# The softmax statistics of two quantised attention blocks: scores computed twice and summed by TensorE

### What is the reference?

```python
def fq_sym(x):   # one step for the whole tensor, all batches
    delta = jnp.maximum(jnp.max(jnp.abs(x)), 1e-08) / 127
    return jnp.clip(jnp.round(x / delta), -128, 127) * delta
def fq_zero(x):
    delta = jnp.maximum(jnp.max(x), 1e-08) / 255
    return jnp.clip(jnp.round(x / delta), 0.0, 255) * delta
def attention(x, ctx, Wq, Wk, Wv, Wo, bo, heads):
    q, k, v = fq_sym(x @ Wq), fq_sym(ctx @ Wk), fq_sym(ctx @ Wv)
    ...                                   # split into heads
    w = softmax(einsum('bhnd,bhmd->bhnm', q, k) * dh ** -0.5)
    w = fq_zero(w)                        # needs the largest weight of all
    return einsum('bhnm,bhmd->bhnd', w, v) ... @ Wo + bo
```

### What was edited?

Both statistics stages are rewritten. A first pass still computes each pair's scores with queries on the partitions, into two units; VectorE takes the negated row maxima and nothing else of them. GpSimd splits these into three bfloat16 parts beside the query integers, TensorE turns those rows (`shifted`), and nine steps later a second pass computes the scores minus their maxima with the keys on the partitions. ScalarE does one exp for each unit (in self-attention one head and 512 columns; in cross-attention two heads, or one) into SBUF, in float32. TensorE then sums over the keys: float32 matmuls with a block of ones, four heads in four column groups, all batches accumulated in one bank. At the end VectorE takes the minimum of that bank and TensorE turns it back. The largest over the partitions comes from a transpose, a VectorE reduction and a matmul with ones (`SharedMaxima`). The first batch's integers are made by VectorE, three context products move into the projection stage, and in the apply stage VectorE splits only the first batch's shifts, GpSimd the rest. The exp table is loaded right behind the logarithm.

```diff
+class SharedMaxima:
+    def __init__(self, P, count, turned_bank, shared_bank):
+        self.P, self.count = P, count
+        self.turned_rows = P.G.psum[0:count, turned_bank * 512:turned_bank * 512 + 128]
+        self.shared = P.G.psum[:, shared_bank * 512:shared_bank * 512 + count]
+        self.largest, self.diagonal = P.sb("largest", [count, 1]), P.sb("diagonal", [count, count])
+        self.turned, self.found, self.spread, self.ready = (
+            P.event(n, 1).sem for n in ("largest_turned", "largest_found", "largest_spread", "largest_shared"))
+    def tensor_turn(self, pe, columns):
+        self.P.nc.tensor.transpose(self.turned_rows, columns, self.P.G.ident[:, :]).then_inc(self.turned, 1)
+    def vector_find(self, v):
+        nc, n = self.P.nc, self.count
+        v.wait_ge(self.turned, 1)
+        nc.vector.tensor_reduce(self.largest[:, :], self.turned_rows, AX.X, ALU.max).then_inc(self.found, 1)
+        v.wait_ge(self.found, 1)
+        nc.vector.tensor_scalar(self.diagonal[:, :], self.P.G.ident[0:n, 0:n], self.largest[:, 0:1], None, ALU.mult) \
+            .then_inc(self.spread, 1)
+    def tensor_share(self, pe):
+        pe.wait_ge(self.spread, 1)
+        self.P.nc.tensor.matmul(self.shared, self.P.G.ones_rows[0:self.count, :], self.diagonal[:, :],
+                                start=True, stop=True).then_inc(self.ready, 1)
...
+def score_scales(nc, v, step, done, S, shared):
+    nc.vector.tensor_scalar(S[:, DELTA:DELTA + 3], shared, 1e-8, 1.0 / Q_LEVELS,
                             ALU.max, ALU.mult).then_inc(step, 1)
...
+                for c in range(EARLY_CONTEXT):
+                    project_context(nc, G, G.psum[:, c * 512:(c + 1) * 512], c // 2, c % 2).then_inc(context_ready, 1)
+                pe.wait_ge(*maxima_ready.at(0, 1))
+                shared.tensor_turn(pe, S[:, AMAX:AMAX + 3])
+                pe.wait_ge(made.sem, 3)
+                shared.tensor_share(pe)
...
+def statistics_phase(nc, G, name, own_kv):
...
+        scores_of = lambda n: G.psum[:, n % 2 * 1024:(n % 2 + 1) * 1024] \
             .rearrange("p (a t k) -> p a t k", a=2, t=HALVES)[:, :, :, 0:keys]
+        exp_bank = lambda m: G.psum[:, 2048 + m % 2 * 512:2048 + (m % 2 + 1) * 512]
+        GROUP = B // 2
+        sum_rows = lambda i: G.psum[:, 3072 + i // GROUP * N:3072 + (i // GROUP + 1) * N]
+        sum_bank = G.psum[:, 3072:3584]
+        turn_bank = G.psum[:, 3584:4096]
+        start_bank = lambda c: G.psum[:, 2048 + c * 512:2048 + (c + 1) * 512]
+        as_bf16 = lambda bank: bank.bitcast(BF16)
...
+        shifted = P.sb("shifted", [128, 2, QT, N], BF16)
...
+        E = P.sb("E", [128, E_UNITS, 512])
+        USED = GROUP * QT
+        ones = P.sb("ones", [128, USED, SLOT])
...
-            return t[:, i * HALVES:(i + 1) * HALVES, 2 * p:2 * p + 2].rearrange("p t h -> p h t")
+            units = [[(h, k) for k in range(KT)] for h in range(HEADS)]
+            unit_step = [h // 2 for h in range(HEADS)]
+        else:
+            units = [[(4 * j + r, 0), (4 * j + 4 + r, 0)] for j in (0, 2) for r in range(PER_TILE)]
+            units += [[(4 * (QT - 1) + r, 0)] for r in range(PER_TILE)]
+            unit_step = list(range(8)) + [8, 8, 9, 9]
+        U, QUADS = len(units), len(units) // 4
...
+            for p, js in zip((6, 10, 12), SHIFT_TILES):
+                turns.setdefault(i * PAIRS + p, []).append((i, "shifted", js))
+        if own_kv:
+            free = [0, 1, 2, 3] + list(range(81, 90))
+            for n, c in zip(free, range(EARLY_CONTEXT, 2 * B)):
+                turns.setdefault(n, []).append((c // 2, "ctx", (c % 2,)))
...
+                def split_maxima(i, group):
+                    js = SHIFT_TILES[group]
+                    h0, h1 = js[0] * PER_TILE, (js[-1] + 1) * PER_TILE
+                    done = 4 * (i * len(SHIFT_TILES) + group)
+                    slots = G.q_int[:, i * HALVES * PADDED:(i + 1) * HALVES * PADDED] \
+                        .rearrange("p (t h s) -> p t h s", t=HALVES, s=SLOT)
+                    g.wait_ge(max_ready, i * PAIRS + h1 // 2)
+                    left = G.max_all[:, i * HALVES:(i + 1) * HALVES, h0:h1]
+                    for n in range(SHIFTS):
+                        last = nc.gpsimd.tensor_copy(slots[:, :, h0:h1, DH + n], left)
+                        if n < SHIFTS - 1:
+                            last.then_inc(split, 1)
+                            g.wait_ge(split, done + 2 * n + 1)
+                            rest = remainder[:, n, :, h0:h1]
+                            nc.gpsimd.tensor_tensor(rest, left, slots[:, :, h0:h1, DH + n], ALU.subtract) \
+                                .then_inc(split, 1)
+                            g.wait_ge(split, done + 2 * n + 2)
+                            left = rest
+                    last.then_inc(shifts_ready, 1)
                 bo = G.qw["l0s_bo" if own_kv else "l0c_bo"]
...
+                nc.gpsimd.memset(ones[:, :, :], 0.0).then_inc(ones_ready, 1)
+                g.wait_ge(q_scaled_ready, 1)
+                nc.gpsimd.memset(raw_rows(G.q_raw, 0), 0.0).then_inc(q_cleared, 1)
+                scale_integers(1)
+                query_integers(1)
+                g.wait_ge(ones_ready, 1)
+                for j in range(USED):
+                    last = nc.gpsimd.memset(ones[:, j, j:j + 1], 1.0)
+                nc.gpsimd.memset(ones[:, 0, USED:], 1.0).then_inc(ones_ready, 1)
...
+                def scores(n, t):
+                    i, p = divmod(n, PAIRS)
+                    for a in range(2):
+                        h = 2 * p + a
+                        j, r = h // PER_TILE, h % PER_TILE * SLOT
+                        last = nc.tensor.matmul(scores_of(n)[:, a, t, :],
+                                                q_turned[r:r + SLOT, i % 2, j, t * 128:(t + 1) * 128],
+                                                k_of(i, j, r, 0, keys), start=True, stop=True, tile_position=(r, 0))
+                    return last
...
+                def unit(i, u, n):
+                    h, k = units[u][n]
+                    j, r = h // PER_TILE, h % PER_TILE * SLOT
+                    return nc.tensor.matmul(exp_bank(i * U + u)[0:key_parts, n * N:(n + 1) * N],
+                                            k_of(i, j, r, k * 128, k * 128 + key_parts),
+                                            shifted[r:r + SLOT, i % 2, j, :], start=True, stop=True,
+                                            tile_position=(r, 0))
...
+                def sums(i, quad, half):
...
+                        h, _ = units[u][half]
+                        r = h % PER_TILE * SLOT
+                        last = nc.tensor.matmul(sum_rows(i)[r:r + SLOT, :],
+                                                ones[0:key_parts, i % GROUP * QT + h // PER_TILE, :],
+                                                E[0:key_parts, (i * U + u) % E_UNITS, half * N:(half + 1) * N],
+                                                start=(i % GROUP, quad, half) == (0, 0, 0),
+                                                stop=(i % GROUP, quad, half) == (GROUP - 1, QUADS - 1, len(units[u]) - 1),
+                                                skip_group_check=True)
+                    if half == len(units[4 * quad]) - 1:
+                        last.then_inc(quads_summed, 1)
...
+                for n in range(TOTAL):
+                    for i, u in units_at.get(n, []):
+                        m, cols = i * U + u, len(units[u]) * N
+                        act.wait_ge(turned_scores, m + 1)
+                        if m >= E_UNITS:
+                            act.wait_ge(quads_summed, (m - E_UNITS) // 4 + 1)
+                        nc.scalar.activation(E[0:key_parts, m % E_UNITS, 0:cols], exp_bank(m)[0:key_parts, 0:cols],
+                                             ACT.Exp, scale=S[0:key_parts, SCORE:SCORE + 1]).then_inc(exp_ready, 1)
+                    for i, kind, js in turns.get(n, []):
+                        if kind in ("shifted", "ctx"):
+                            act.wait_ge(turn_filled, number[i, kind, js] + 1)
+                            copy_chunk(turn_bank, i, kind, js, copy).then_inc(turn_read, 1)
+                act.wait_ge(step, 1)
+                copy(summed_rows[:, :], sum_bank).then_inc(sums_read, 1)
...
+                for n in range(TOTAL):
+                    if n < STEPS:
+                        i, p = divmod(n, PAIRS)
+                        v.wait_ge(scores_ready, n + 1)
+                        nc.vector.tensor_reduce(
+                            G.max_all[:, i * HALVES:(i + 1) * HALVES, 2 * p:2 * p + 2].rearrange("p t h -> p h t"),
+                            scores_of(n), AX.X, ALU.max, negate=True).then_inc(max_ready, 1)
+                    for i, kind, js in turns.get(n, []):
+                        if kind in ("k", "q"):
+                            v.wait_ge(turn_filled, number[i, kind, js] + 1)
```

(96 more changed lines are left out.)

440 lines of the change are left out of this document (194 added, 246 removed).

### Where does the old version spend its time?

One profiled execution on the slowest core, in us unless ns is written; L12 is line 12 of the kernel. 1 busy time (PEld: TensorE's weight loads), 2 busy tenths in 40 slices (PEclk: granted clock), 3 DMA queues, 4 the chain that ended last, 5 costly groups with the idle time before them and its releaser, 6 DMA issues. The chain is left out here.

```text
span 1035.6 us, 12400 instructions; the slowest of 8 cores (1025.6 to 1035.6 us)
## 1 busy us (share of the span) xinstructions
PE 717.1 (69%) x3996; PEld 408.9 (39%) x3996; DVE 606.9 (59%) x1210; ACT 522.9 (50%) x1509; POOL 193.0 (19%) x249
## 2 busy tenths in 40 slices
PE   5999555555553189989623332399998889868886
PEld 3555222222221034444311111166665656655763
DVE  2444169999999667787459998321544431432532
ACT  0111148777777567677139999410372621174251
POOL 1000044444443200100034443100001000100200
PEclk9999855555555568999955555599999999788998
DMA  9200000000000000000060000020203240400000
GB/s 228 51 1 0 1 0 1 1 0 1 1 1 0 1 1 1 2 1 2 8 215 2 1 1 0 1 100 5 76 2 106 118 134 1 143 1 1 1 1 13
DMA packets 10127, 31.60 MB, mean 31 GB/s; under 512 B 2768, under 2 KB 6384, under 8 KB 9296
## 3 DMA queue, kind: packets, MB, share of 16 engines
q1 hardware_dynamic: 9776, 29.34, 9.2%
q10 hardware_dynamic: 288, 1.48, 0.5%
HBM read 30.48 MB, written 0.33 MB: 30 GB/s over the span
## 5 line engine op out<-in xcount | busy, mean ns | idle before, releaser
L1478 DVE TENSOR_REDUCE max_all<-units 128x4 f32<-128x1024 f32 (+1 forms) x160 | 149.2, 932 | 5.4 <-PE units L1367 3.4
L1427 ACT ACTIVATE units<-units,l0s_statistics_bias,scalars 128x256 f32<-128x256 f32 x192 | 103.6, 546 | 14.5 <-DVE l0s_statistics_bias L1491 14.5
L1726 ACT ACTIVATE l0s_apply_E<-units,scalars 128x1024 f32<-128x1024 f32 x80 | 87.5, 1116 | 28.2 <-PE units L1648 28.2
L1146 PE MATMUL units<-l0s_wqkv_sb,project_turned 128*128 128x320 f32 (+1 forms) x288 | 96.1, 463 | 1.5 <-DVE project_turned L1024 1.5
L1367 PE MATMUL units<-arena,l0s_statistics_q_turned 32*128 32x256 bf16 x320 | 47.2, 399 | 65.8 <-ACT units L1427 65.1
L1427 ACT ACTIVATE units<-units,l0c_statistics_bias,scalars 128x120 f32<-128x120 f32 x192 | 82.4, 436 | 6.7 <-DVE l0c_statistics_bias L1491 6.6
L1299 POOL TENSOR_TENSOR s_statistics_differences<-s_statistics_differences 128x512 f32<-128x512 f32 x64 | 63.5, 992 | 115.9 <-ACT s_statistics_differences L1419 113.4
L1367 PE MATMUL units<-ctx_k_turned,l0c_statistics_q_turned 32*128 32x120 bf16 x320 | 26.3, 284 | 70.7 <-ACT units L1427 70.0
L1803 DVE TENSOR_SCALAR l0s_apply_E_int<-l0s_apply_E 128x1024 bf16<-128x1024 f32 x80 | 54.9, 688 | 29.4 <-ACT l0s_apply_E L1726 29.2
L1162 ACT ACTIVATE arena<-units 128x960 f32<-128x960 f32 x16 | 15.5, 972 | 101.4 <-PE units L1146 101.4
L1146 PEld LDWEIGHTS units<-l0s_wqkv_sb,project_turned 128*128 128x128 f32 (+1 forms) x288 | 46.7, 187 | 47.9 <-issue 40.3
(11 more groups left out here) (326 smaller groups left out, 1543.6 us busy)
## 6 DMA issues: line engine op xcount, KB each, us to landing
arena<-in_l0f_w SPq DMA_DIRECT2D x1, 3840.0 KB, 16.3
weights<-in_l1f_w SPq DMA_DIRECT2D x1, 3840.0 KB, 13.7
x_sb<-in_x SPq DMA_DIRECT2D x1, 1920.0 KB, 19.6
arena<-in_l0f_w SPq DMA_DIRECT2D x1, 1600.0 KB, 19.8
weights<-in_l1f_w SPq DMA_DIRECT2D x1, 1600.0 KB, 16.8
arena<-in_l_wo SPq DMA_DIRECT2D x1, 1600.0 KB, 7.9
l0s_wqkv_sb<-in_l0s_wqkv ACTq DMA_DIRECT2D x1, 1440.0 KB, 9.8
weights<-in_l1s_wo SPq DMA_DIRECT2D x1, 800.0 KB, 5.2
```

The costliest lines, as they stand in the source:

```text
L1146: last = nc.tensor.matmul(qkv(n)[:, part, :], norm.channels(i, k, t), w[0:ck, k, part * C:(part + 1) * C], start=k == 0, stop=k == 2)
L1427: last = nc.scalar.activation(part, part, ACT.Exp, bias=bias[:, (i * A_PAIRS + b) % 2, a, t:t + 1], scale=S[:, SCORE:SCORE + 1], accum_out ...
L1478: nc.vector.tensor_reduce(maxima, units(n), AX.X, ALU.max).then_inc(max_ready.sem, 1)
L1726: nc.scalar.activation(E[0:kk, n % BUFFERS], unit(n)[0:kk, :, 0:KT * N], ACT.Exp, scale=S[0:kk, SCORE:SCORE + 1]).then_inc(exp_ready.sem, 1)
```

### What were the times without the change?

| | |
|---|---|
| time, median of 3 | 1034.86 us (1034.18 to 1037.02) |
| the profiled execution | 1037.36 us, its span 1035.6 us on the slowest core (1025.6 to 1035.6) |
| busy over the span | TensorE 717.1 us (69%), VectorE 606.9 (59%), ScalarE 522.9 (50%), GpSimd 193.0 (19%) |
| mean granted TensorE clock | 0.769 of full speed on the slowest core, 0.777 at most |
| self statistics, 136 to 345 us | VectorE busy 201.71 of 209 us, ScalarE 157.01 |
| cross statistics, 531 to 648 us | ScalarE busy 108.51 of 117 us, VectorE 104.34 |

### Faster or slower?

The edit saved 4.3% of the run time.

The changed kernel takes 991.34 us (987.09 to 1052.7, 4 runs), before it was 1034.52 us in the same measurement. The ratio is 0.9566, with an interval of 0.9526 to 0.9606: 43 us less by the medians, 45 by the ratio, where 70 were forecast. The kernel before took 1034.3 to 1035.1 us in the measurements of the experiments.

What follows compares the result with a forecast made beforehand. TensorE was taken to decide self statistics and, with GpSimd close behind, cross statistics. Savings of 47 (self) + 17 (cross) + 8 (starts) - 2 (ends) = 70 us gave 965 us, range 925 to 1010.

Steps and rivals of the forecast that it cites:

- Self statistics falls from VectorE's 209 us to TensorE's 162, 47 us saved: Self statistics: TensorE decides instead of VectorE, 19 us a batch and 10 us of lag at the end, 47 us saved.
- The price of a batch: Self statistics, TensorE's work for one batch: estimated 17 us at full clock, over 30 at half; 19 us expected.
- the 30 transposes: Self statistics: about 30 transposes a batch, counted beside 10 groups each of scores, shifted scores and sums, 17 us together.
- Cross statistics falls from 117 to about 100 us, 17 us saved: Cross statistics: half the sums and exps, about 11.5 us a batch, GpSimd's splits close behind, 17 us saved.
- I expect the busier TensorE to be granted more: Statistics stages: clock would rise above 0.50 with TensorE busier, as apply, busy 127 of 139 us, is granted 0.88.
- The 11.5 us a batch: Cross statistics: price of one batch with half the sums and exps, giving about 100 us for 117.
- At half clock TensorE would need 19 us a batch in cross statistics and 31 in self: Both statistics stages, clock at half and sums not overlapping: 90 us more than now, kernel near 1115 us; slower 0.05.
- the slower outcome: Whole kernel slower, chance 0.05; strongest way there: half clock and sums not overlapping in both statistics stages, near 1115 us.
- the bad case: Both statistics stages: clock stays at half and sums do not overlap, 90 us more, kernel near 1115 us; slower 0.05.
- Eight microseconds saved over the two starts: Starts of both statistics stages: first batch's integers on VectorE and no partition reduction by GpSimd save 8 us.
- The ends and the apply stage come out 2 us worse: Stage ends: TensorE detour and turned sums cost some 3 us each; shorter split, earlier table load return about 4.

### Why the forecast range held and one large term of the prediction was wrong

The kernel went from 1034.5 to 991.3 us, inside the forecast range of 925 to 1010 and 26 us above the forecast of 965. **The main cause of the gain is self statistics (the first attention's stage of row maxima and row sums), 45.5 us shorter from the first scores to the first exp of the next stage (221.5 to 176.0), because two passes of scores and the sums ran on TensorE, most of the time at full clock. The main cause of the missing gain is cross statistics, the same stage for the second attention, where TensorE got the same kind of work at half clock and the stretch became 11.3 us longer.** Which property of the work decides whether the clock is granted stays open.

- *Self statistics falls from VectorE's 209 us to TensorE's 162, 47 us saved.* Right in cause: TensorE decides, and the busier TensorE was granted more, 0.89 for 0.50. The size came out, 163.0 us from first scores to last sum, but with some luck, since the parts fell otherwise. A batch of ten steps takes 16.1 us at full clock, not 19; but for the first 36 us the clock was 0.50, where eight steps took 2.32 us each (core 2), and behind the last scores the stage needed 25.6 us, not 10, since nine context products of 1.34 us each stand there. The price of a batch was itself two errors that met: four sums were carried at 1.06 us and took 0.64, while the 30 transposes had next to nothing in it (ten groups of scores and ten of shifted scores at 0.305 us and ten of sums at 1.06 make 16.7 of the 17 us). That the clock carries the gain: at 2.32 us a step, 80 steps and those 25.6 us would make about 211 us, an estimate, and no gain on the 209 of before. And when the work was made lighter, with the sums of this stage in bfloat16, TensorE stayed at 0.50 and the kernel took 1008.5 us, 19 us more.
- *Cross statistics falls from 117 to about 100 us, 17 us saved.* Wrong, and the step that failed is "I expect the busier TensorE to be granted more", taken for both stages. It held in self statistics and not here: TensorE was busy 118 of 129 us at 0.50 throughout. The 11.5 us a batch (of ten steps) of the forecast was the right price at full clock: in a run with dense float32 products added in the first 24 steps, the 11 steps right behind them, still at full clock, took 1.15 us each, and 1.54 once it had fallen. At half clock TensorE's own work sets the step. With the cross sums alone in bfloat16 the kernel took 965.9 us, 24 us less, at the same clock. With cross statistics alone put back to the old form it took 983.2 us, 7 us less than with the whole change.
- *At half clock TensorE would need 19 us a batch in cross statistics and 31 in self.* This was the price named for the slower outcome, in which the clock stays at half and the sums do not overlap; it measured 15.2 us and 23.2. The sums did overlap, in four column groups: a group of four took 0.64 us at full clock and 1.08 at half, where the forecast had 1.06 at full. So one half of the bad case came true, in one of the two stages, and cost 11 us, where 19 us a batch would have made 152 us of 117.
- *Eight microseconds saved over the two starts.* Right in direction, low in size: 6.7 and 5.1 us by the slowest cores. From the last scalar (the score scale) to the first cross scores it is 4.9 us on every core, for 11.8 to 17.3; the rest of that stretch grew, as told in the next point. The forecast gave the credit to two things together, VectorE making the first integers and the missing reduction over partitions. Either of them alone makes the start short: with cross statistics in the old form, GpSimd making the first integers and no reduction ahead of it, it was 4.9 us, and with the reductions back on GpSimd and VectorE making the integers it was 4.9 us too. But the latter leaves the delay behind the reduction, which falls on GpSimd's later work: its first arithmetic waited 6.8 to 7.4 and, ahead of cross statistics, 10.1 to 15.1 us. There the second batch came 10.6 us later for it (core 0), and the kernel took 1003.9 us, 14 us more. Not all of the 14 us are the delay: the clock also rose later in self statistics, on the slowest core 68 us into the stage.
- *The ends and the apply stage come out 2 us worse.* About right: self apply is 3.3 us longer; from the last exp of the statistics to the first apply exp it took 12.9 and 11.4 us, and now from the last sum 13.0 and 9.3. The stretch from the last apply exp to the first cross scores holds a loss of its own. From that exp's start to the last scalar it grew from 19.7 to 27.0 us on the slowest cores: 12 records of the output projection took 6.53 us for 3.47 and 12 of the last query projection 7.18 for 4.05, at lowered clock, and the largest over the partitions by way of TensorE took about 1 us more than GpSimd's. What the clock costs there differs from core to core (the stretch took 20.7 to 27.0 us; at 458 to 464 us core 0 had a clock of 0.83, core 2 had 1.00), and no run tells what decides it.

Added up, self statistics, the starts and the rest are near the forecast, and the 28 us between 17 saved and 11 lost in cross statistics are the miss.

### What carries over to other kernels?

Before work moves to TensorE, price it at both clock levels, stage by stage, from rows at either level; a high busy time in one stage is no promise that another will be granted the clock. If a stage is TensorE-bound at the lower level, halving the records of its products (bfloat16 for float32, which also rounds the values) pays, 24 us here; in a stage that holds the higher level the same saving can lose the clock, and cost 19 us here. A reduction over partitions on GpSimd can be followed by 7 to 15 us of standstill, ahead of that engine's next arithmetic; look there in the timeline, not at its own 0.4 us.

### What did the runs show of the hardware that was not expected?

- Two stages with TensorE busy 92% of their time were granted different clocks, 0.89 and 0.50. Lighter work in the first (bfloat16 sums, still busy 86.7 of 90 us) brought it to 0.50, added float32 products in the second brought it to 1.00, and it was 0.50 again 10 us after the last of them. The Trainium skill ("TensorE: Matmul & The Clock Gate", "Part 1: The HAM clock gate") says that the two levels are 1.2 and 2.4 GHz, that the lower one is the default and that activity releases the throttle; the traces agree on two levels, 0.50 and 1.00 of full speed. Which of two stages would be granted the higher one could not be read from their busy columns.
- The same kernel got the higher level at different times on different cores: with two dense products added to each step of cross statistics at about 490 us on three cores and 538 us on three others, whose spans were then 16 to 23 us longer.
- After a partition_all_reduce of 0.39 us GpSimd ran two memsets at once and then stood still for 12.56 us before its first arithmetic (10.1 to 15.1 us over the cores ahead of cross statistics, 6.8 to 7.4 ahead of self statistics).
- Four float32 sums of 256 columns in four column groups, eight records, took 0.64 us at full clock, where one such record alone lasts 0.38.
